# Layer 1 attention: where the turn of the next group's maxima stands in the PE and DVE streams

## The edit

In steps with 1 < g + 1 < G (g = 1 to 6), the transpose on PE and the copy on DVE now come after the first maximum of group g + 2. In step 6 no maxima are left, so only steps 1 to 5 have a new order. On DVE the copy thereby also comes behind `landmark_max`.

```diff
                 ahead = g + 2 < G
                 if ahead:
                     landmark_scores(g + 2)
-                if 1 < g + 1 < G:
-                    turn_maxima(g + 1)
                 for u in range(2 * GH):
                     if ahead:
                         maxima(g + 2, u)
+                    if u == 0 and 1 < g + 1 < G:
+                        turn_maxima(g + 1)
                     if u < GH:
                         value_scores(g, u)
...
                 ahead = g + 2 < G
-                if 1 < g + 1 < G:
-                    max_copy(g + 1)
                 if ahead:
                     landmark_max(g + 2)
                 for u in range(2 * GH):
                     if ahead:
                         maxima(g + 2, u)
+                    if u == 0 and 1 < g + 1 < G:
+                        max_copy(g + 1)
                     if u == 2 and g >= 1:
                         values(g - 1)
```

## The computation

```python
Q, K, V = heads of (x @ Wq.T + bq), (x @ Wk.T + bk), (x @ Wv.T + bv)
Q_lm = Q.reshape(b, h, 128, 4, d).mean(axis=-2)
K_lm = K.reshape(b, h, 128, 4, d).mean(axis=-2)
kernel_1 = softmax(einsum('bhld,bhmd->bhlm', Q, K_lm), axis=-1)
kernel_2 = softmax(einsum('bhmd,bhnd->bhmn', Q_lm, K_lm), axis=-1)
kernel_3 = softmax(einsum('bhmd,bhld->bhml', Q_lm, K), axis=-1)
X = (kernel_1 @ _iterative_inv(kernel_2)) @ (kernel_3 @ V)
```

## Where the time went without the edit

| | |
|---|---|
| Time, median of 3 runs | 475.83 us (471.56 to 478.76) |
| Time of the profiled execution | 471.08 us |
| Span of the profiled execution | 469.0 us |
| PE busy | 420.0 us (90%) |
| DVE busy | 284.7 us (61%) |
| ACT busy | 237.8 us (51%) |
| POOL busy | 125.5 us (27%) |
| Idle of DVE before `max_copy`, until the transpose | 8.3 us, 7 times |
| Chain that ended last: PE, DVE, SP issue, DMA | 65%, 14%, 6%, 3% |

### Profiler output for the unedited kernel

How to read it: one execution, slowest core, us unless ns; L and a number is a source line. 1 busy time by engine, 2 the same in 40 slices (tenths; PEclk the granted TensorE clock), 3 DMA queues, 4 the chain that set the end, 5 groups by cost and what they waited for, 6 DMA issues and landing times.

```text
span 469.0 us, 7747 instructions
## 1 busy us (share of the span) xinstructions
PE 420.0 (90%) x2745; PEld 254.3 (54%) x2745; DVE 284.7 (61%) x654; ACT 237.8 (51%) x452; POOL 125.5 (27%) x149
## 2 busy tenths in 40 slices
PE   7988899999887988889798987999999989888896
PEld 5452222333232573384354446999799867753544
DVE  2777797877822554855788632664367355655672
ACT  1525476776777534726575563443553355432330
POOL 7571311112110110001733220663357143311000
PEclk9979899999899999999899798999999999789999
DMA  6572458000011000471255021000000000000000
GB/s 178 159 164 82 116 131 184 11 2 1 2 38 27 1 0 3 137 186 43 95 146 134 1 46 35 1 1 0 2 2 1 0 2 1 0 2 0 0 24 22
DMA packets 29483, 23.25 MB, mean 50 GB/s; under 512 B 14606, under 2 KB 26406, under 8 KB 29446
## 3 DMA queue, kind: packets, MB, share of 16 engines
q1 hardware_dynamic: 29446, 22.77, 19.1%
HBM read 17.29 MB, written 5.24 MB: 48 GB/s over the span
## 4 chain that ended last, share of the span: by engine, by line
PE 65%; DVE 14%; SPq 6%; ACT 6%; issue 5%; DMA 3%; POOL 1%; DVEq 0%; ACTq 0%; POOLq 0%
PE ps L1003 9%; PE ps L995 8%; PE ps L566 6%; PE ps L556 4%; PE ps L701 3%; PE ps L534 3%; DMA QS<-negT 3%; PE ps L983 2%; PE ps L877 2%; PE ps L788 2%; PE ps L687 2%; PE ps L930 2%; SPq L354 2%; SPq L309 2%; PE ps L718 1%
## 5 line engine op out<-in xcount | busy, mean ns | idle before, releaser
L1717 ACT ACTIVATE PT<-ps 128x512 f32<-128x512 f32 x128 | 70.1, 601 | 36.7 <-PE ps L556 36.3
L1120 DVE TENSOR_REDUCE negm<-ps 128x1 f32<-128x512 f32 x112 | 71.4, 683 | 18.7 <-PE ps L534 18.6
L2011 POOL TENSOR_TENSOR late<-late 128x544 f32<-128x544 f32 (+1 forms) x36 | 41.8, 1162 | 72.3 <-ACT late L1842 72.2
L995 PE MATMUL ps<-late 128*128 128x136 f32 x384 | 54.2, 286 | 0.9 <-DVE late L1520 0.8
L556 PE MATMUL ps<-QS,KS 75*128 75x512 bf16 x128 | 48.0, 390 | 5.5 <-DMA QS<-negT 3.8
L1842 ACT ACTIVATE late<-ps 128x544 f32<-128x544 f32 x48 | 29.9, 624 | 44.5 <-PE ps L995 44.5
L995 PEld LDWEIGHTS ps<-late 128*128 128x128 f32 x384 | 49.9, 195 | 3.8 <-DVE late L1520 3.4
L534 PE MATMUL ps<-KS,QS 72*128 72x512 bf16 x112 | 44.2, 403 | 0.3
L1509 DVE SCALAR_TENSOR_TENSOR late<-ps,late 128x544 f32<-128x544 f32 (+1 forms) x36 | 22.9, 636 | 35.4 <-ACT late L1842 35.1
L1003 PE MATMUL ps<-late 128*128 128x136 f32 (+1 forms) x288 | 41.2, 286 | 2.8 <-DVE late L1509 2.8
L1003 PEld LDWEIGHTS ps<-late 128*128 128x128 f32 x288 | 38.5, 198 | 6.2 <-DVE late L1509 4.9
(11 more groups left out here) (262 smaller groups left out, 754.1 us busy)
## 6 DMA issues: line engine op xcount, KB each, us to landing
QS<-parts_layer SPq DMA_DIRECT2D x24, 120.0 KB
KS<-parts_layer SPq DMA_DIRECT2D x24, 120.0 KB
QS<-parts_layer SPq DMA_DIRECT2D x24, 96.0 KB
KS<-parts_layer SPq DMA_DIRECT2D x24, 96.0 KB
parts_layer<-early SPq DMA_DIRECT2D x16, 128.0 KB, 1.8
parts_layer<-QS SPq DMA_DIRECT2D x8, 160.0 KB, 1.8
parts_layer<-early SPq DMA_DIRECT2D x8, 160.0 KB, 1.9
xT<-in_xT SPq DMA_DIRECT2D x2, 256.0 KB, 3.0
```

The costliest lines, as they stand in the source:

```text
L995: r = mm(head_ps(l, j, 0, WA), Wl[l][:, j, 0:P], Wl[l][:, j, :], start=True, stop=True)
L1120: v.tensor_reduce(negm[:, g % 2, u:u + 1], bank(m % 3), AX.X, ALU.max, negate=True).then_inc(S["smax_done"], 1)
L1717: f(PT[:, k % 2 * 4 + n % GH, :], bank(3 + n % 3), ACT.Exp, scale=MAPS).then_inc(S["exp_done"], 1)
L2011: g_.tensor_tensor(Fl[l][:, :, at:WA], Wl[l][:, :, at:WA], W2l[l][:, :, at:WA], ALU.subtract).then_inc(S["f_ready"], 1)
```

## On the chip

The edit cost 1.1% of the run time.

The kernel after the change takes 477.76 us (median of 15 executions, 472.95 to 481.86); the kernel before, timed beside it, takes 473.75 us (15 executions, 468.05 to 478.76). The ratio is 1.0107 with a 95% interval of 1.0077 to 1.0137, which on 473.75 us is +5.1 us (+3.6 to +6.5). The change makes the kernel slower by about 1%. The ratio compares only the fast executions of each kernel, those within 1.5% of its fastest, so it is not the ratio of the two medians, which are 4.0 us apart. Executions of one kernel differ by several us, and the copy of group 1, which stands ahead of the changed steps, came anywhere between 224.0 and 230.4 us in the eight profiles told of here; stages are therefore counted from the start of that copy.

A forecast was written before the change was run, and what follows sets the result against it. PE and DVE were taken to bound each other in the loop, about 6.75 us a step. Release 0.7 us later, 0.5 us back in steps 4 and 5, perhaps 0.5 us for late rows: +0.7 us, 476.5 us, range 472.0 to 480.5.

The forecast's parts named there:

- within 2% of before: Whole kernel: the time after the change stays within 2% of the time before; chance 0.96.
- Its sum, +0.7 us: Whole kernel: release 0.7 us later, 0.5 us back in steps 4 and 5, perhaps 0.5 us for late rows.
- The gain of a step, at most 0.27 us: DVE's gap ahead of the copy: only 0.27 us of 0.70 goes, as DVE still waits for PE's landmark scores.
- The copy 1.0 us later: On DVE: the copy moves behind two reductions of 0.67 us each and, less 0.27 us, lands about 1.0 us later.
- PE's release 0.7 us later: Chain from step 2's copy through row DMA and queued fetches: PE released 0.7 us later, swallowing the gains of steps 1 to 3.
- Late rows of groups 3 and 6 costing 0.5 us: Rows of groups 3 and 6 land close to when they are read and may cost another 0.5 us.
- The clock: PE after its stop at 256 to 258 ran at clock 0.50; several more 6 us stretches would cost about 3 us each.
- its slow rival: Whole kernel: about 486 us if late rows stop PE in every step, with half clock; slower by over 2%, chance 0.03.

## Afterwards

### Why the prediction was right, and which term of it was too small

The forecast was 476.5 us in a range of 472.0 to 480.5; 477.76 us was measured, and within 2% of before held. Its sum, +0.7 us, was too small, though: the measured ratio of 1.0107 is +5.1 us (+3.6 to +6.5). That the time came out only 1.3 us from the forecast is in part luck: the forecast started from 475.83 us, the median of three executions of before, and fifteen beside the change gave 473.75.

The main cause of the slowdown is the later copy in step 2: the maxima of group 3 come more than 1 us later, since DVE now does two reductions of about 0.68 us first. With step 2 alone put back to the old order the ratio to before was 0.9993 (0.9938 to 1.0048) in place of 1.0107, so the loss needs step 2. The profiles show the way it takes. SP, which issues DMAs in program order, holds the fetches of the last stacks and the rows of group 4 back behind the rows of group 3. PE waits for the rows of group 4 in step 4, and stands 3.79 us instead of 2.01. The loop is 6.2 us longer in the profile after: 1.8 us by PE's later release; 1.2 us in step 4 behind the stop, where PE goes on at a granted clock of 0.50 (1.2 GHz) at once and the first four value scores take 0.61 us instead of 0.40; and 3.2 us by a second stretch at half clock in steps 6 and 7, whose cause is open.

That the clock carries part of the loss is shown by filling the stop with matmuls whose result is not read. With the copy still as late, the ratio to before fell to 1.0019 (0.9959 to 1.0079), and the stretch from PE's release to the end of the loop from 32.72 to 26.15 us. But the kernel before gained from such filling too: 0.9955 (0.9906 to 1.0004). With both filled the change is still 2.6 us slower by the medians, so by the medians the later release and the clock each carry roughly half of the loss; the spread of the runs does not divide it more closely. The granted clock, averaged over all executions, agrees: 0.944 with the change, 0.953 before, 0.957 with step 2 put back, and 0.961 in both kernels with a filled stop.

Point by point:

- **The gain of a step, at most 0.27 us: right.** DVE's gap fell from 0.70 to 0.42 us, and the distance of two copies in full-speed steps from 6.75 to 6.48 us. DVE waited for PE's landmark scores, not for the transpose, as argued.
- **The copy 1.0 us later: right.** With the start of the loop taken off it was 1.0 us later in step 1. In step 2 the change and the change with step 2 put back were 1.30 us apart, and two kernels with equally late fetches, one with the new order in step 2 alone and one in all steps but 2, were 1.20 us apart.
- **PE's release 0.7 us later: the mechanism right, the size too small.** The change and the change with step 2 put back were released 1.99 us apart, more than the copy itself moved. The rows of group 4 went out 0.96 us later with the change and then took 6.45 instead of 5.42 us until PE read them. That they queue behind the stack fetches is argued, not tried, and why this last stretch scatters (5.4 to 6.7 us in the six profiles without filling) is open. On this the Trainium skill, "DMA: Bandwidth & Descriptors", section on queues, rings and completion order, says that each DMA engine takes descriptors in ring order; 5.4 to 6.7 us for rows of 5 KB agree with that, but no run here tested it.
- **Late rows of groups 3 and 6 costing 0.5 us: wrong.** PE did not stop for rows anywhere else with the change; the new order in step 2 alone gave one wait of 0.20 us and PE's new order alone one of 0.17.
- **The clock: named, but not in the sum.** The forecast put half clock into its slow rival alone, and asked for late rows in every step. No other stop for rows was needed. The term that failed is thus the release in the sum, which put it 0.7 us later, where it came 1.8 to 2.0 us later, and counted the stop by its own length only. Behind the stop the profiles show 28.26 us before and 32.72 after: 4.5 us that the sum lacked, 1.2 of them in step 4 and 3.2 in the second stretch at half clock.

The Trainium skill, "TensorE: Matmul & The Clock Gate", section on HAM oscillation, describes this pattern: a wait of PE on a DMA throttles its clock, and the next burst starts slow. The three profiles with stops of 3.15, 3.75 and 3.79 us agree, with value scores of 0.61 us behind them; behind stops of 1.52, 1.89 and 2.01 us they took 0.40 us, and the clock fell only later in step 4. Filling the stop removed the slow start, as the rule of the Trainium skill in the same section, against long idle gaps of PE, would have it.

What stays open: the times of the kernel with only step 2 changed (1.0042, 0.9979 to 1.0106) do not by themselves tell its loss from none, and DVE's new order alone has no ratio; for these two the case rests on one profile each. The second stretch at half clock, near 280 us, is not tied to the stop in step 4 by any run: 1.5 us of it came also with PE's new order alone, behind the shortest stop, and in the kernel before with its stop filled, and none in the change with its stop filled. It may be chance of the single execution; against that speaks the averaged clock, which by an estimate (0.953 less 0.944, over some 473 us, at a clock of one half) means about 8 us more at half clock with the change, where step 4 has about 3 us more in the two profiles.

### What to carry to other kernels

A copy that takes an engine's gap may stand at the head of a chain that crosses other engines; before moving it back, follow its result through every in-order queue, and look at what else waits in that queue behind it. The gain here was 0.27 us a step on DVE, and the price was paid elsewhere, at the one step where PE was already waiting for DMA. Price a stop of PE not by its length alone but also by the clock at which PE works behind it: the step behind the stop took about 6.6 us with the stop filled by matmuls whose result is not read, 8.8 us behind stops of 1.5 to 2.0 us and 9.7 to 9.9 us behind stops of 3.2 to 3.8 us. And look at a stop for such a gain before a change as well: here it may be worth 2 us in the kernel before.

### What the runs showed of the hardware that was not expected

In the kernel before, the clock did not fall in the stop of 2.01 us but about 2.2 us after PE had gone on, in the middle of dense work; it stayed at 0.50 until about 267.5 us. With that stop filled, PE's clock stayed at 1.00 from 260 to 280 us, and the step behind it took 6.69 us in place of 8.76. The two other kernels with a short stop, of 1.52 and 1.89 us, likewise began at full speed, fell to half 1.7 and 2.5 us later, and took 8.76 and 8.77 us for the step. So a stop can be paid for later than where it stands, and a window of low clock in busy work is to be read together with the idle time ahead of it.
